# Spare blocks of a graph layer's gather: 13 instead of 4, by byte addresses, from two engines' queues

## The chip, the cores and the metric

One core of a Trainium2 chip runs the kernel. The metric is device time in microseconds of one execution. The engines here are TensorE (PE; PEld is its weight load), VectorE (DVE), ScalarE (ACT), GpSimd (POOL) and SyncE (SP); each takes its instructions in order and waits on semaphores that others count up. SyncE, ScalarE and GpSimd can also issue DMAs.

## The reference

The layer adds to `x` (12500 nodes, 64 features) a message-passing term over 412500 edges. Each edge carries 32 attributes.

```python
h = maximum(layernorm(x), 0)
h0 = attr @ W0 + b0
g = gelu(gelu(h0) @ W1 + b1) @ W2 + b2
score = (h0 + g) @ W3 + b3            # one row of 64 per edge
msg = h[src] * score                  # a row of h fetched by the edge's source
wV = segment_sum(msg, dst) / maximum(count(dst), 1)
out = x + wV @ Wo + bo
```

The edges are sorted by destination; the sources are in no order, so `h[src]` is one fetch of 256 bytes per edge.

## The kernel before, in words

The edges are cut into 403 blocks of 1024 (8 tiles of 128). A first stage computes `h`, writes it to HBM (`h_rows`), finds each block's least and greatest destination, and folds the last three weights into two (`w_gelu`, `w_attr`). Then every block passes these steps, each on the engine named:

- SyncE loads the edge attributes, two blocks at a time (`load_attr`, L269), into a ring of eight blocks (`IN_RING`). The load of blocks b + 7 and b + 8 waits for the score of block b. Every eight blocks it loads their source numbers (`load_idx`, L260).
- GpSimd fetches the rows of `h` with eight indirect DMAs a block (`gather`, L377), 128 rows each, into a ring of 16 blocks (`G_RING`). It waits until the slot's last message is done, and until the score of eight blocks back (`LAG`) is done.
- TensorE runs `first` (L510, attributes to h0), `second` (L518), `last` (L524 to L533, the score) and `sums` (L544, L551, the sum of messages by destination within a window of 64 nodes, through a one-hot matrix). Its order in a step is `second(b)`, `first(b+2)`, `sums(b-3)`, `last(b-1)`.
- ScalarE runs two GELUs a block, `gelu_first` (L437) and `gelu_second` (L443), in the order `gelu_second(b)`, `gelu_first(b+2)`.
- VectorE makes the one-hot matrix (L728), the message (L745, score times fetched row) and adds the window to the accumulator (L844 to L855).

A few blocks are *spare blocks*: GpSimd skips them, and their 1024 rows are fetched one by one by SyncE, each as a DMA of one row, into one of two buffers of their own (`spare`, `SPARE_BUFS`). Before, each 81st block is one, 4 in all. `ahead(b)` (L329) is SyncE's work for block b: first `spare_rows(b)`, which issues as many rows as keep SyncE at 14 rows a block (`SPARE_ROWS`), 8 behind one load of their 8 source numbers into registers (L313, L317), then on each second block the wait for the score and the attribute load. So the rows stand ahead of the attribute loads in SyncE's queue. The message of a spare block waits for all its rows instead of for a ring slot. The last row of the fourth spare block is issued long before the kernel ends, and from there SyncE has only attributes and source numbers to load.

At the end, from block 391 on, the accumulated sums are projected (L586), divided by the counts and added to `x`.

Of the kernel before, what the change touches and what calls it, by code (L numbers as in the profile page):

```python
# [22 lines left out]
I32 = mybir.dt.int32  # L23
# [5 lines left out]
P = 128  # L29
N = 12500  # L30
D = 64
# [17 lines left out]
EPS = 1e-5  # L49

G_RING = 16
PERIOD = 5 * G_RING + 1
SPARES = NB // PERIOD
SPARE_BUFS = 2
SPARE_ROWS = 14
IDX_GROUP = 8
IDX_GROUPS = 4
LAG = 8
# [22 lines left out]
def edge_gated_layer(nc, x, edges, src, dst, dst_rows, weights, out):  # L81

    with ExitStack() as ctx:
# [47 lines left out]
        g1 = sb("g1", [P, 2, HALF])  # L131
        rows = sb("rows", [P, G_RING, TILES, D])
        spare = sb("spare", [P, SPARE_BUFS, TILES, D])
        spare_idx = sb("spare_idx", [P, SPARES, TILES], I32)

        rows_i = rows[:, G_RING // 2:G_RING, :, :].rearrange("p (c k) t d -> p c (k t d)", c=CHUNKS
                                                             ).bitcast(I32)
# [49 lines left out]
        idx_in = [sem(f"idx_in{q}") for q in range(IDX_GROUPS)]  # L187
        gathered = [sem(f"gathered{s}") for s in range(G_RING)]
        spare_idx_in = sem("spare_idx_in")
        spare_in = [sem(f"spare_in{k}") for k in range(SPARES)]  # L190
        h0_done = sem("h0_done")
        g1_done = sem("g1_done")
# [48 lines left out]

        def is_spare(s):

            return s % PERIOD == PERIOD - 1 and s // PERIOD < SPARES

        def place(b):

            return b - min(b // PERIOD, SPARES)

        def tiles_of(b):  # L250
            return LAST_TILES if isinstance(b, int) and b == NB - 1 else TILES
# [4 lines left out]
        @block.sync  # L256
        def _(sp):
            def load_idx(group, part, n=IDX_GROUP):

                sp.dma_start(idx[:, part, 0:n, :],  # L260
                             src[bass.ds(group * IDX_GROUP, n), :, :].rearrange("b p t -> p b t")
                             ).then_inc(idx_in[part], 16)

            def load_attr(b):

                n, half = min(2, NB - b), b // 2 % (IN_RING // 2)
                halves = edges[b:b + n, :, :, :].rearrange("o g f (j c) -> j (g f) o c", j=2)
                for j in range(2):
                    sp.dma_start(attr[j * 2 * DE:(j + 1) * 2 * DE, half * 2:half * 2 + n, :, :  # L269
                                      ].rearrange("p o k e -> p o (k e)"), halves[j]  # L270
                                 ).then_inc(attr_in[half], 16)

            load_idx(0, 0)
            for c in range(LN_STEPS):
                cols = slice(c * LN_ROWS, (c + 1) * LN_ROWS)
                for p0, p1 in ((0, SPLIT), (SPLIT, NP)):
                    sp.dma_start(xs[p0:p1, cols, :], x_nodes[p0:p1, cols, :]).then_inc(x_in[c], 16)
            for c in range(CHUNKS):
                n = len(range(c, NB, CHUNKS))
                for p0, p1 in ((0, SPLIT_BOUNDS), (SPLIT_BOUNDS, n)):  # L280
                    sp.dma_start(rows_i[p0:p1, c, :],
                                 dst_rows[c + p0 * CHUNKS:c + (p1 - 1) * CHUNKS + 1:CHUNKS, :]
                                 ).then_inc(rows_in[c], 16)
            sp.dma_start(wp[:, :], weights).then_inc(weights_in, 16)
            load_attr(0)
            load_idx(1, 1)
            sp.dma_start(dst_i[:, :, :], dst).then_inc(dst_in, 16)
            for b in range(2, IN_RING, 2):
                load_attr(b)
            for part in range(2, IDX_GROUPS):  # L290
                load_idx(part, part)
            sp.dma_start(x_late[:, :, :], x[N_EARLY:N, :].rearrange("(t p) d -> p t d", p=NP)
                         ).then_inc(x_late_in, 16)

            sp.wait_ge(bounds_step, 1 + 2 * CHUNKS)
            sp.dma_start(bounds_dram.rearrange("m (p c) -> p m c", p=P), bounds[:, :, :]
                         ).then_inc(bounds_out, 16)
            sp.wait_ge(bounds_out, 16)
            sp.dma_start(base_b[:, :], bounds_dram[0:1, 0:NB].broadcast_to([P, NB])
                         ).then_inc(base_in, 16)  # L300
            sp.dma_start(top[:, :], bounds_dram[1:2, 0:NB]).then_inc(base_in, 16)

            sp.dma_start(spare_idx[:, :, :],
                         src[PERIOD - 1:SPARES * PERIOD:PERIOD, :, :].rearrange("k p t -> p k t")
                         ).then_inc(spare_idx_in, 16)
            sp.wait_ge(spare_idx_in, 16)
            sp.wait_ge(h_out, 32 * LN_STEPS)

            def spare_part(k, p):

                if p == 0 and k >= SPARE_BUFS:
                    sp.wait_ge(msg_done, (k - SPARE_BUFS + 1) * PERIOD)
                _, nodes = nc.values_load_multi_w_load_instructions(  # L313
                    spare_idx[p:p + 1, k, :], engines=(mybir.EngineType.SP,), min_val=0, max_val=N - 1,
                    skip_runtime_bounds_check_because="a source is a node, and the DMA checks its bounds")
                for t in range(TILES):
                    sp.dma_start(spare[p:p + 1, k % SPARE_BUFS, t, :], h_dram[bass.ds(nodes[t], 1), :]  # L317
                                 ).then_inc(spare_in[k], 16)

            parts = [(k, p) for k in range(SPARES) for p in range(P)]  # L320
            spare_done = [0]

            def spare_rows(b):

                while spare_done[0] < len(parts) and (spare_done[0] + 1) * TILES <= (b + 1) * SPARE_ROWS:
                    spare_part(*parts[spare_done[0]])
                    spare_done[0] += 1

            def ahead(b, s):  # L329

                spare_rows(b)
                if b % 2 == 1 and b + IN_RING - 1 < NB:
                    sp.wait_ge(score_done, b + 1)
                    load_attr(b + IN_RING - 1)

            GROUPS = -(-NB // IDX_GROUP)

            def group_ahead(group, part, n=IDX_GROUP):

                for u in range(IDX_GROUP):  # L340
                    ahead(group * IDX_GROUP + u, group * IDX_GROUP + u)

                sp.wait_ge(msg_done, group * IDX_GROUP + IDX_GROUP)
                load_idx(group + IDX_GROUPS, part, n)

            for group in range(GROUPS - IDX_GROUPS):
                group_ahead(group, group % IDX_GROUPS,
                            min(IDX_GROUP, NB - (group + IDX_GROUPS) * IDX_GROUP))
            for b in range((GROUPS - IDX_GROUPS) * IDX_GROUP, NB - IN_RING + 1):
                ahead(b, b)  # L350

            for half in range(2):
                k0, k1 = half * len(groups) // 2, (half + 1) * len(groups) // 2
                c0, c1 = groups[k0][0], sum(groups[k1 - 1])
                sp.wait_ge(y_ready, k1)
                sp.dma_start(y_nodes[:, c0:c1, :], ln_y[:, c0:c1, :]).then_inc(y_out, 16)
            sp.wait_ge(y_ready, len(groups) + 1)
            sp.dma_start(out[N_EARLY:N, :].rearrange("(t p) d -> p t d", p=NP), y_late[:, :, :]
                         ).then_inc(y_out, 16)
            sp.wait_ge(y_out, 16 * 3)  # L360
            sp.wait_ge(h_out, 32 * LN_STEPS)
# [46 lines left out]
        def _(act):  # L408
# [71 lines left out]
            gelu_first(2, 2)  # L480
            gelu_first(3, 3)
            act.wait_ge(w_last_ready, 7)
            for b in range(2, NB):
                gelu_second(b, b)
                if b + 2 < NB:
                    gelu_first(b + 2, b + 2)


        @block.tensor
# [171 lines left out]
        def _(dve):  # L661
# [70 lines left out]
            def message(b, s):  # L732
# [3 lines left out]
                if is_spare(s):  # L736
                    k = s // PERIOD
                    dve.wait_ge(spare_in[k], 16 * BLOCK)
                    near = spare[:, k % SPARE_BUFS, :, :]
                else:  # L740
                    slot = place(s) % G_RING
                    used = uses(b - min(s // PERIOD, SPARES), G_RING) - 1
                    dve.wait_ge(gathered[slot], used * 16 * TILES + 16 * n)
                    near = rows[:, slot, 0:n, :]
                dve.tensor_tensor(msg[:, s % 2, 0:n, :],  # L745
# [39 lines left out]

            dve.wait_ge(base_in, 32)
            chained(dve.tensor_tensor(span[:, :], top[:, :], base_b[0:1, :], ALU.subtract))
            chained(dve.tensor_reduce(widest[:, :], span[:, :], AX_X, ALU.max))  # L790
# [141 lines left out]
            with dve.Else():  # L932
                for k in range(BIAS_STEPS):
                    bias_residual(k, 0)
                bias_late(0)
                wide(0, 0)
                for k in range(SPARES):
                    spare_block = (k + 1) * PERIOD - 1
                    blocks_loop(dve, max(1, k * PERIOD), spare_block, G_RING, wide)
                    wide(spare_block, spare_block)  # L940
                blocks_loop(dve, SPARES * PERIOD, NB, G_RING, wide)
                dve.sem_inc(acc_done, 1)
                output_early()

# [58 lines left out]
```

## Time and profile before

| | us |
|---|---|
| median of 3 runs | 5500.03 |
| lowest, highest | 5457.58, 5553.89 |
| the profiled execution | 5537.57 |
| its span, first to last instruction | 5535.7 |
| busy in it: TensorE, its weight load, GpSimd | 3160.6, 2097.8, 3018.6 |
| busy in it: VectorE, ScalarE | 1074.9, 573.3 |

No engine is busy for more than 57% of the span. SyncE's work is all sequencing (register operations and DMA issues), which doesn't count as busy; it is read from its queue's lines, where they stand as SPq. "issue" in the chain and in the waits is time in which an engine waited for nothing that the profile shows.

### The profile page before, as it was taken

How to read it: one execution, taken by the hardware profiler on the slowest of the kernel's cores; microseconds unless marked ns; L12 is line 12 of the kernel's file. 1: busy time of each engine (PE TensorE's matmuls, PEld its weight loads, DVE VectorE, ACT ScalarE, POOL GpSimd, SP SyncE). 2: the span in 40 equal slices, each digit the busy share in tenths (PEclk: the TensorE clock that was granted, in tenths of full speed). 3: DMA queues.
4: the chain of work that ended last, by engine and by line, in shares of the span. 5: the costliest groups of instructions: out<-in, count | busy, mean ns of one | idle time of the engine just before them, and what ended most of it. 6: DMA issues, size and time to landing. Idle time of an engine off the chain costs nothing.

```text
span 5535.7 us, 47545 instructions
## 1 busy us (share of the span) xinstructions
PE 3160.6 (57%) x12308; PEld 2097.8 (38%) x12309; DVE 1074.9 (19%) x2563; ACT 573.3 (10%) x838; POOL 3018.6 (55%) x3196
## 2 busy tenths in 40 slices
PE   3645556555545546464545555654554677667667
PEld 1433334333333324343323333333333444444446
DVE  5111111111111111111111111111111222222123
ACT  2100001000010001010100000000100111111110
POOL 6544555545454555545555555555554666666662
PEclk8766767667777767677766767776666877777777
DMA  4111111111111111111111111111111111111111
GB/s 107 29 28 27 27 29 30 28 28 27 29 28 29 27 29 29 27 29 29 29 26 28 29 28 30 28 28 29 29 27 28 37 34 34 34 35 34 35 34 34
DMA packets 225168, 175.55 MB, mean 32 GB/s; under 512 B 120316, under 2 KB 172029, under 8 KB 224616
## 3 DMA queue, kind: packets, MB, share of 16 engines
q0 software_dynamic: 102112, 104.77, 10.7%
q1 hardware_dynamic: 122256, 65.99, 4.6%
q10 hardware_dynamic: 616, 3.20, 0.1%
q14 instruction: 174, 1.43, 0.1%
q8 instruction: 10, 0.16, 0.0%
HBM read 167.30 MB, written 6.40 MB: 31 GB/s over the span
## 4 chain that ended last, share of the span: by engine, by line
SPq 45%; issue 37%; PE 15%; DVE 1%; another core or an unknown queue 1%; DMA 0%; ACT 0%; DVEq 0%
SPq L317 36%; SPq L313 6%; SPq L269 3%; PE ps_wb L544 1%; PE ps_sa L529 1%; PE ps_sb L533 1%; PE ps_sb L529 1%; PE ps_sb L524 1%; PE ps_sa L533 1%; PE ps_wa L544 1%; PE ps_h0a L510 1%; PE ps_sa L524 1%; PE ps_h1a L518 1%; PE ps_h1b L518 1%
## 5 line engine op out<-in xcount | busy, mean ns | idle before, releaser
L377 POOL DMA_INDIRECT rows<-h_rows,idx x3143 | 2972.7, 946 | 2449.6 <-DVE msg L745 1266.3
L510 PE MATMUL ps_h0a<-attr,w_in 128*128 128x256 f32 x808 | 325.7, 536 | 1730.3 <-DMA attr<-in_edges 1649.1
L510 PEld LDWEIGHTS ps_h0a<-attr,w_in 128*128 128x128 f32 x808 | 197.2, 261 | 1921.8 <-DMA attr<-in_edges 1757.1
L844 DVE TENSOR_REDUCE cnt_new<-ps_wb 1x64 f32<-1x256 f32 x201 | 84.9, 422 | 2579.8 <-PE ps_wb L551 1515.2
L544 PE MATMUL ps_wa<-ln_sq,msg 128*128 128x128 f32 x1616 | 282.6, 297 | 269.1 <-issue 268.1
L544 PEld LDWEIGHTS ps_wa<-ln_sq,msg 128*128 128x128 f32 x1616 | 249.4, 206 | 309.8 <-issue 299.7
L544 PE MATMUL ps_wb<-ln_sq,msg 128*128 128x128 f32 x1608 | 311.1, 348 | 77.7 <-issue 76.5
L544 PEld LDWEIGHTS ps_wb<-ln_sq,msg 128*128 128x128 f32 x1608 | 308.7, 264 | 113.8 <-issue 91.3
L443 ACT ACTIVATE g<-ps_h1a,wp 128x512 f32<-128x512 f32 x202 | 138.9, 688 | 1766.2 <-remote 1231.2
L745 DVE TENSOR_TENSOR msg<-ps_sa,rows 128x512 f32<-128x512 f32 x200 | 138.1, 690 | 881.5 <-remote 734.1
L437 ACT ACTIVATE g<-ps_h0a,wp 128x512 f32<-128x512 f32 x202 | 138.6, 686 | 1608.2 <-PE ps_h0a L510 1266.9
L529 PE MATMUL ps_sa<-w_attr,attr 128*128 128x256 f32 x808 | 280.2, 470 | 39.7 <-issue 38.8
L443 ACT ACTIVATE g<-ps_h1b,wp 128x512 f32<-128x512 f32 x201 | 138.3, 688 | 1388.7 <-remote 651.7
L533 PE MATMUL ps_sb<-w_gelu,g 128*128 128x128 f32 x1608 | 261.9, 310 | 34.0 <-issue 33.5
L533 PE MATMUL ps_sa<-w_gelu,g 128*128 128x128 f32 x1616 | 266.5, 315 | 25.8 <-issue 24.2
L533 PEld LDWEIGHTS ps_sa<-w_gelu,g 128*128 128x128 f32 x1616 | 262.6, 229 | 48.1 <-issue 32.6
L533 PEld LDWEIGHTS ps_sb<-w_gelu,g 128*128 128x128 f32 x1608 | 257.8, 226 | 57.1 <-issue 41.0
L524 PE MATMUL ps_sa<-b_last,wp 1*128 1x512 f32 x404 | 269.6, 747 | 16.5 <-issue 16.4
L529 PE MATMUL ps_sb<-w_attr,attr 128*128 128x256 f32 x804 | 272.5, 467 | 5.3 <-issue 5.2
L524 PE MATMUL ps_sb<-b_last,wp 1*128 1x512 f32 x402 | 272.2, 761 | 3.1 <-issue 3.1
L518 PE MATMUL ps_h1b<-g,wp 128*128 128x512 f32 x402 | 241.8, 686 | 53.2 <-ACT g L437 47.1
L529 PEld LDWEIGHTS ps_sa<-w_attr,attr 128*128 128x128 f32 x808 | 161.2, 220 | 249.9 <-issue 235.0
(96 smaller groups left out, 2482.7 us busy)
## 6 DMA issues: line engine op xcount, KB each, us to landing
spare<-h_rows SPq DMA_DIRECT2D x4096, 0.2 KB
attr<-in_edges SPq DMA_DIRECT2D x402, 128.0 KB
rows<-h_rows,idx POOLq DMA_INDIRECT x3143
xs<-in_x SPq DMA_DIRECT2D x4, 700.0 KB
h_rows<-ln_d ACTq DMA_DIRECT2D x4, 700.0 KB
dst_i<-in_dst SPq DMA_DIRECT2D x1, 1612.0 KB
idx<-in_src SPq DMA_DIRECT2D x50, 32.0 KB
rows<-in_dst_rows SPq DMA_DIRECT2D x4, 384.0 KB
```

What stands on the lines that cost most here:

```text
L269: sp.dma_start(attr[j * 2 * DE:(j + 1) * 2 * DE, half * 2:half * 2 + n, :, :].rearrange("p o k e -> p o (k e)"), halves[j]).then_inc(attr_ ...
L313: _, nodes = nc.values_load_multi_w_load_instructions(spare_idx[p:p + 1, k, :], engines=(mybir.EngineType.SP,), min_val=0, max_val=N - 1, ...
L317: sp.dma_start(spare[p:p + 1, k % SPARE_BUFS, t, :], h_dram[bass.ds(nodes[t], 1), :]).then_inc(spare_in[k], 16)
L377: pool.indirect_dma_start(rows[:, slot, t, :], None, table, bass.IndirectOffsetOnAxis(ap=idx[:, part, at, t:t + 1], axis=0),).then_inc(gat ...
L437: act.activation(g1[:, s % 2, :], ps_h0[s % 2][:, :], ACT.Gelu, bias=b0).then_inc(g1_done, 1)
L443: act.activation(g2[:, s % 2, :], ps_h1[s % 2][:, :], ACT.Gelu, bias=wp[:, C_B1:C_B1 + 1]).then_inc(g2_done, 1)
L510: mm = pe.matmul(ps_h0[s % 2][:, j * 2 * P:(j + 1) * 2 * P], w_in[:, j, :], attr[:, s % IN_RING, :, :].rearrange("p k e -> p (k e)"), star ...
L518: pe.matmul(ps_h1[s % 2][:, :], w1, g1[:, s % 2, :], start=True, stop=True).then_inc(h1_done, 1)
L524: pe.matmul(ps_s[s % 2][:, :], one_row.to_broadcast([1, P]), b_last[0:1, :, :].rearrange("p t d -> p (t d)"), start=True, stop=False, skip ...
L529: pe.matmul(four, attr[:, s % IN_RING, k, :], w_attr[:, :].rearrange("p (j c) -> p j c", j=2), start=False, stop=False, skip_group_check=True)
L533: mm = pe.matmul(ps_s[s % 2][:, j * 2 * D:(j + 1) * 2 * D], g2[:, s % 2, j * P:(j + 1) * P], w_gelu[:, :], start=False, stop=(j == TILES / ...
L544: pe.matmul(window[0:m * D, 0:m * WIN], msg[:, s % 2, t:t + m, :].rearrange("p t d -> p (t d)"), hot[:, k, t:t + m, :].rearrange("p t n -> ...
```

## The change

Thirteen blocks are spare instead of 4: each 31st, the first being block 29. Their rows are no longer SyncE's alone. A spare block's 1024 rows are cut into 32 parts of 32 rows (`PARTS`, `LOADED`); SyncE fetches the first 19 parts (608 rows), at 20 rows a block, and ScalarE the other 13 (416 rows), 7 rows behind each GELU from block 2 on. One load puts 32 values into registers instead of 8. The values are no longer node numbers but byte addresses: VectorE multiplies the table of sources by 256 once, ahead of the plan, and the DMA takes its row from a view of `h_rows` as bytes. SyncE and ScalarE wait for that multiply (`spare_at_ready`) before their first row. The table of sources comes by 13 small DMAs instead of one. In the other path of the kernel, for a block that spans more than 64 nodes and not taken with these inputs, a loop is written out.

```diff
-PERIOD = 5 * G_RING + 1
-SPARES = NB // PERIOD
+PERIOD = 31
+SPARE_AT = PERIOD - 2
+SPARES = len(range(SPARE_AT, NB, PERIOD))
 SPARE_BUFS = 2
-SPARE_ROWS = 14
+LOADED = 32
+PARTS = BLOCK // LOADED
+Q = LOADED // TILES
+SP_PARTS = 19
+SP_ROWS = 20
+ACT_ROWS = 7
+ROW_BYTES = 4 * D
...
+        h_bytes = h_dram.rearrange("n d -> (n d)").bitcast(mybir.dt.uint8)
+        spare_bytes = spare[:, :, :, :].bitcast(mybir.dt.uint8)
...
-            def spare_part(k, p):
-                if p == 0 and k >= SPARE_BUFS:
-                    sp.wait_ge(msg_done, (k - SPARE_BUFS + 1) * PERIOD)
-                _, nodes = nc.values_load_multi_w_load_instructions(
-                    spare_idx[p:p + 1, k, :], engines=(mybir.EngineType.SP,), min_val=0, max_val=N - 1,
...
-                for t in range(TILES):
-                    sp.dma_start(spare[p:p + 1, k % SPARE_BUFS, t, :], h_dram[bass.ds(nodes[t], 1), :]
-                                 ).then_inc(spare_in[k], 16)
+            def spare_part(k, q):
+                if q == 0 and k >= SPARE_BUFS:
+                    sp.wait_ge(msg_done, (k - SPARE_BUFS) * PERIOD + SPARE_AT + 1)
+                _, at = nc.values_load_multi_w_load_instructions(
+                    spare_idx[q:q + 1, k, :], engines=(mybir.EngineType.SP,),
+                    min_val=0, max_val=(N - 1) * ROW_BYTES,
...
+                for r in range(LOADED):
+                    p, t = q * Q + r // TILES, r % TILES
+                    sp.dma_start(spare_bytes[p:p + 1, k % SPARE_BUFS, t, :],
+                                 h_bytes[bass.ds(at[r], ROW_BYTES)].unsqueeze(0)).then_inc(spare_in[k], 16)
...
-                while spare_done[0] < len(parts) and (spare_done[0] + 1) * TILES <= (b + 1) * SPARE_ROWS:
+                while parts_done[0] < len(parts) and (parts_done[0] + 1) * LOADED <= (b + 2) * SP_ROWS:
...
+            act.wait_ge(spare_at_ready, 1)
+            act.wait_ge(h_out, 32 * LN_STEPS)
+            rows_ahead = [(k, q, r) for k in range(SPARES) for q in range(SP_PARTS, PARTS) for r in range(LOADED)]
...
+            def spare_rows(first_row):
+                for k, q, r in rows_ahead[first_row:first_row + ACT_ROWS]:
+                    if r == 0:
...
+                        _, at[:] = nc.values_load_multi_w_load_instructions(
...
+                    act.dma_start(spare_bytes[p:p + 1, k % SPARE_BUFS, t, :],
+                                  h_bytes[bass.ds(at[r], ROW_BYTES)].unsqueeze(0)).then_inc(spare_in[k], 16)
             for b in range(2, NB):
                 gelu_second(b, b)
+                spare_rows((b - 2) * 2 * ACT_ROWS)
                 if b + 2 < NB:
                     gelu_first(b + 2, b + 2)
+                spare_rows((b - 2) * 2 * ACT_ROWS + ACT_ROWS)
...
+            dve.wait_ge(spare_idx_in, 16 * SPARES)
+            dve.tensor_scalar(spare_idx[:, :, :], spare_idx[:, :, :], ROW_BYTES, None, ALU.mult
+                              ).then_inc(spare_at_ready, 1)
             dve.wait_ge(base_in, 32)
```

## Rows read from the trace of the kernel before

**Rows 1.** Stage view: stretch, its length, then each engine's busy us (instructions).

```profile
0.00:300.00 300.00, 137.48 (x474) 86.06 (x476) 98.58 (x163) 55.16 (x68) 174.58 (x189) 0.74 0.28 65
300.00:4280.00 3980.00, 2134.65 (x8386) 1419.54 (x8385) 680.34 (x1676) 377.09 (x559) 2095.88 (x2216) 0.71 0.14 28
4280.00:4300.00 20.00, 20.00 (x81) 13.62 (x80) 4.92 (x12) 3.44 (x5) 7.64 (x9) 0.78 0.18 39
4300.00:5400.00 1100.00, 763.71 (x2887) 495.07 (x2885) 239.91 (x581) 126.73 (x190) 714.38 (x756) 0.75 0.17 34
5400.00:5536.00 136.00, 104.77 (x486) 83.55 (x486) 51.11 (x132) 10.90 (x16) 26.11 (x28) 0.71 0.14 34
```

**Rows 2.** SyncE's row line: min/median/max ns, first and last start.

```profile
L317 SPq FUSED_REGOPS  x4096: 1/37/1397, 57.4 to 4281.2; - x196
L317 SPq MOVE spare<-h_rows x4096: 1/29/1407, 57.7 to 4281.3; - x196
L317 SPq DMA_DIRECT2D spare<-h_rows x4096: 1/225/1399, 59.1 to 4281.4; - x196
```

**Rows 3.** The chain that ended last, whole span: shares by engine and by line.

```profile
SPq 45%; issue 37%; PE 15%; DVE 1%; another core or an unknown queue 1%; DMA 0%; ACT 0%; DVEq 0%
SPq L317 36%; SPq L313 6%; SPq L269 3%; PE ps_wb L544 1%; PE ps_sa L529 1%; PE ps_sb L533 1%; PE ps_sb L529 1%; PE ps_sb L524 1%; PE ps_sa L533 1%; PE ps_wa L544 1%; PE ps_h0a L510 1%; PE ps_sa L524 1%; PE ps_h1a L518 1%; PE ps_h1b L518 1%
```

**Rows 4.** Waits, whole span: total us, times, longest us.

```profile
PE ps_h0a L510 <- DMA attr<-in_edges: 1649.1, 103, 35.4
POOL rows L377 <- DVE msg L745: 1266.3, 152, 51.5
```

**Rows 5.** GpSimd's gather line, and its idle time put down to "issue".

```profile
L377 POOL DMA_INDIRECT rows<-h_rows,idx x3143: 941/947/962, 63.6 to 5484.6; - x197
...
  issue: 916.4, 2954
```

**Rows 6.** Register loads of SyncE and VectorE, and the attribute issue, by line.

```profile
L313 SPq TENSOR_LOAD <-spare_idx x512: 1/783/994, 56.7 to 4277.3; - x171
...
L860 DVEq TENSOR_LOAD <-base_b x403: 299/304/920, 113.3 to 5526.5; - x135
...
L269 SPq DMA_DIRECT2D attr<-in_edges x404: 1/602/1095, 8.7 to 5489.1; - x135
```

**Rows 7.** SyncE's timeline, two stretches: start us, us, merged issues.

```profile
2315.64 29.50 SPq L317 DMA_DIRECT2D spare<-h_rows  x18
...
2353.90 11.36 SPq L317 DMA_DIRECT2D spare<-h_rows  x24
```

**Rows 8.** Stage view of the same two stretches, columns as in rows 1.

```profile
2315.60:2345.30 29.70, 6.22 (x31) 3.95 (x29) 4.82 (x12) 2.54 (x5) 22.68 (x24) 0.68 0.14 26
2345.30:2365.70 20.40, 10.82 (x30) 7.41 (x31) 2.45 (x6) 0.69 (x1) 0.06 (x2) 0.50 0.05 15
```

**Rows 9.** Pieces of the chain, 2758 to 2810 us: start us, us, what.

```profile
2763.36 0.69 SPq L317
...
2767.63 0.70 SPq L313
2768.33 0.70 issue
```

**Rows 10.** Stage view of two stretches without SyncE's rows, columns as in rows 1.

```profile
4993.00:5007.00 14.00, 13.31 (x62) 9.15 (x60) 2.46 (x6) 1.77 (x3) 10.65 (x12) 0.92 0.19 38
5007.00:5024.00 17.00, 4.80 (x13) 3.15 (x14) 0.13 (x1) 0.69 (x1) 9.77 (x11) 0.56 0.12 21
```

**Rows 11.** VectorE's timeline ahead of the plan: start us, us.

```profile
101.98 1.22 DVE L720 SCALAR_TENSOR_TENSOR rows<-ln_d,ps_wa 128x1024 f32<-128x1024 f32 x1
103.12 0.56 DVE L789 TENSOR_TENSOR span<-top,base_b 1x403 int32<-1x403 int32 x1
```

**Rows 12.** ScalarE's timeline: the first GELU of block 8.

```profile
152.30 0.69 ACT L437 ACTIVATE g<-ps_h0a,wp 128x512 f32<-128x512 f32 x1 [4.98 <-PE ps_h0b L510]
```

More of the change, by code:

```diff
@@ L133, in edge_gated_layer @@
         spare = sb("spare", [P, SPARE_BUFS, TILES, D])
-        spare_idx = sb("spare_idx", [P, SPARES, TILES], I32)
+        spare_idx = sb("spare_idx", [PARTS, SPARES, LOADED], I32)
         rows_i = rows[:, G_RING // 2:G_RING, :, :].rearrange("p (c k) t d -> p c (k t d)", c=CHUNKS
@@ L189, in edge_gated_layer @@
         spare_idx_in = sem("spare_idx_in")
+        spare_at_ready = sem("spare_at_ready")
         spare_in = [sem(f"spare_in{k}") for k in range(SPARES)]
@@ L242, in is_spare @@
         def is_spare(s):
-            return s % PERIOD == PERIOD - 1 and s // PERIOD < SPARES
+            return s % PERIOD == SPARE_AT
         def place(b):
-            return b - min(b // PERIOD, SPARES)
+            return b - (b + PERIOD - 1 - SPARE_AT) // PERIOD
+        h_bytes = h_dram.rearrange("n d -> (n d)").bitcast(mybir.dt.uint8)
+        spare_bytes = spare[:, :, :, :].bitcast(mybir.dt.uint8)
         def tiles_of(b):
@@ L293, in _ @@
                          ).then_inc(x_late_in, 16)
+            for k in range(SPARES):
+                sp.dma_start(spare_idx[:, k, :],
+                             src[k * PERIOD + SPARE_AT, :, :].rearrange("(q r) t -> q (r t)", r=Q)
+                             ).then_inc(spare_idx_in, 16)
             sp.wait_ge(bounds_step, 1 + 2 * CHUNKS)
@@ L301, in _ @@
             sp.dma_start(top[:, :], bounds_dram[1:2, 0:NB]).then_inc(base_in, 16)
[L303 to L306, printed above, removed]
+            sp.wait_ge(spare_at_ready, 1)
             sp.wait_ge(h_out, 32 * LN_STEPS)
-            def spare_part(k, p):
-                if p == 0 and k >= SPARE_BUFS:
-                    sp.wait_ge(msg_done, (k - SPARE_BUFS + 1) * PERIOD)
-                _, nodes = nc.values_load_multi_w_load_instructions(
-                    spare_idx[p:p + 1, k, :], engines=(mybir.EngineType.SP,), min_val=0, max_val=N - 1,
-                    skip_runtime_bounds_check_because="a source is a node, and the DMA checks its bounds")
-                for t in range(TILES):
-                    sp.dma_start(spare[p:p + 1, k % SPARE_BUFS, t, :], h_dram[bass.ds(nodes[t], 1), :]
-                                 ).then_inc(spare_in[k], 16)
@@ L320, in _ @@
-            parts = [(k, p) for k in range(SPARES) for p in range(P)]
-            spare_done = [0]
+            def spare_part(k, q):
[4 more added lines that the diff above has]
+                    min_val=0, max_val=(N - 1) * ROW_BYTES,
+                    skip_runtime_bounds_check_because="a source is a node, and the DMA checks its bounds")
+                for r in range(LOADED):
+                    p, t = q * Q + r // TILES, r % TILES
+                    sp.dma_start(spare_bytes[p:p + 1, k % SPARE_BUFS, t, :],
+                                 h_bytes[bass.ds(at[r], ROW_BYTES)].unsqueeze(0)).then_inc(spare_in[k], 16)
@@ L323, in spare_rows @@
+            parts = [(k, q) for k in range(SPARES) for q in range(SP_PARTS)]
+            parts_done = [0]
             def spare_rows(b):
-                while spare_done[0] < len(parts) and (spare_done[0] + 1) * TILES <= (b + 1) * SPARE_ROWS:
-                    spare_part(*parts[spare_done[0]])
-                    spare_done[0] += 1
+                while parts_done[0] < len(parts) and (parts_done[0] + 1) * LOADED <= (b + 2) * SP_ROWS:
+                    spare_part(*parts[parts_done[0]])
+                    parts_done[0] += 1
@@ L482, in _ @@
             act.wait_ge(w_last_ready, 7)
+            act.wait_ge(spare_at_ready, 1)
+            act.wait_ge(h_out, 32 * LN_STEPS)
+            rows_ahead = [(k, q, r) for k in range(SPARES) for q in range(SP_PARTS, PARTS) for r in range(LOADED)]
+            at = []
+            def spare_rows(first_row):
+                for k, q, r in rows_ahead[first_row:first_row + ACT_ROWS]:
+                    if r == 0:
+                        if q == SP_PARTS and k >= SPARE_BUFS:
+                            act.wait_ge(msg_done, (k - SPARE_BUFS) * PERIOD + SPARE_AT + 1)
+                        _, at[:] = nc.values_load_multi_w_load_instructions(
+                            spare_idx[q:q + 1, k, :], engines=(mybir.EngineType.Activation,),
+                            min_val=0, max_val=(N - 1) * ROW_BYTES,
+                            skip_runtime_bounds_check_because="a source is a node, and the DMA checks its bounds")
+                    p, t = q * Q + r // TILES, r % TILES
+                    act.dma_start(spare_bytes[p:p + 1, k % SPARE_BUFS, t, :],
+                                  h_bytes[bass.ds(at[r], ROW_BYTES)].unsqueeze(0)).then_inc(spare_in[k], 16)
             for b in range(2, NB):
                 gelu_second(b, b)
+                spare_rows((b - 2) * 2 * ACT_ROWS)
                 if b + 2 < NB:
                     gelu_first(b + 2, b + 2)
+                spare_rows((b - 2) * 2 * ACT_ROWS + ACT_ROWS)
         @block.tensor
@@ L741, in message @@
                     slot = place(s) % G_RING
-                    used = uses(b - min(s // PERIOD, SPARES), G_RING) - 1
+                    used = uses(place(b), G_RING) - 1
                     dve.wait_ge(gathered[slot], used * 16 * TILES + 16 * n)
@@ L936, in _ @@
                 wide(0, 0)
[L937 to L941, printed above, removed]
+                for b in range(1, NB):
+                    wide(b, b)
                 dve.sem_inc(acc_done, 1)
```

## The prediction

> **What bounds the kernel now.** I read the profile by stages first, because the kernel has two. ScalarE runs two GELUs per block, so the ScalarE counts of the stage view give the pace: 559 / 2 = 279.5 blocks in 3980 us, 14.24 us a block, while SyncE fetches spare rows, and 190 / 2 = 95 blocks in 1100 us, 11.58 us a block, once it has fetched the last one [rows 1]. The stage that has the extra help is the slower one. So the next thing to see is what SyncE does in it: its first row is issued at 57.4 us and the last at 4281.2 us, 4096 rows in 4223.8 us or 1.031 us a row with everything that comes between [rows 2]; 14 rows a block at that price are 14.4 us, the whole pace. The chain that ended last says the same: SyncE's queue has 45% of the span, its row line 36% and its index load 6%, and "issue" another 37% [rows 3]. The waits show how this reaches the arithmetic: TensorE stood 1649 us for edge attributes that SyncE issues behind the rows, and GpSimd 1266 us for messages that free its ring [rows 4]. GpSimd's gathers are what a spare block saves, but a block of them is 8 x 1.26 = 10.0 us (0.947 us each and 916.4 / 2954 = 0.31 us between two), below both paces [rows 5].
>
> Why a row costs a microsecond is the heart of the case. A row is three instructions, FUSED_REGOPS, MOVE and the DMA, of 37, 29 and 225 ns in the median, each with a maximum of 1.4 us [rows 2]. With GpSimd idle (0.06 us busy in 20.4 us), 24 rows take 11.36 us; less the two loads of 0.783 us among them, 0.41 us a row. While GpSimd gathers without a break (22.68 us of 29.70, which with 0.31 us between two is all of it) only 18 rows come in 29.5 us, 1.64 us a row [rows 6 to 8]. Inside such a burst the chain goes in steps of 0.70 us, whatever the instruction: now the row line, now the load, now "issue" [rows 9]. TensorE shows it without any row as well: in the last stage, in one run of gathers, 62 matmul records in 14 us and then 13 in 17 us [rows 10]. So when gathers run on, an engine gets through about one instruction per 0.70 us; it is the number of instructions that then counts, not their length.
>
> **The change, part by part.** I cost a pair of blocks, since attributes come in pairs.
>
> SyncE before, unhindered: 28 rows x 0.41 + 3.5 loads x 0.783 + 2 attribute issues x 0.602 = 11.5 + 2.7 + 1.2 = 15.4 us [rows 6, 7]; the pair takes 28.5 us. In instructions: 28 x 3 + 3.5 + 2 = 89.5.
>
> SyncE after: 40 rows a pair. *Byte addresses*: the source number is multiplied on VectorE once, so I take the FUSED_REGOPS to go and the MOVE, which the trace names with the DMA's own tiles, to stay: of the 0.41 us, 0.291 are the three durations and 0.12 the hand-overs, 0.04 each, so a row falls to 0.41 - 0.037 - 0.04 = 0.333 us. No row shows the new form: if nothing goes it stays at 0.41, if the MOVE goes too it is 0.264. *32 loaded at once*: 1.25 loads a pair. One value costs VectorE's load 0.304 us, eight cost SyncE 0.783 [rows 6], 0.068 us a value more; 32 by that slope are 2.42 us. The bounds are 0.783 (no dearer) and 3.13 (four of the old loads). Sum: 13.3 + 3.0 + 1.2 = 17.5 us (15.5 to 18.4), and 80 + 1.25 + 2 = 83.25 instructions.
>
> So unhindered work rises to 17.5 / 15.4 = 1.14 and the number of instructions falls to 0.93. Of the pair's 28.5 us, 20 are gathers, in which the count decides, and the rest is the gap, in which time decides; I weigh two thirds to one third: 0.67 x 0.93 + 0.33 x 1.14 = 1.00. The pace stays at 14.2 us a block. By count alone it would be 13.25, by time alone 14.3 to 17.0 (15.5 and 18.4 over 15.4); these are the bounds of the term.
>
> The trace's eight values come at 98 ns each [rows 6]. The Trainium skill (Runtime: NRT & Kernel Launch, Instruction fetch mechanics) puts a bulk register load at about 200 ns a register, against that row; by the page 32 would be 6.4 us, and the whole some 6350 us, as the last rival below works it out from rows.
>
> ScalarE: 14 rows a block, 7 behind each GELU. A pair is 28 x 0.333 + 0.875 x 2.42 = 11.4 us unhindered, and with SyncE's factor 28.5 / 15.4 = 1.85 some 21 us, below 28.4, so it is not the bound by itself. But rows now stand between a finished matmul and its GELU: 2.3 us unhindered, twice a block, and up to 7 x 2 x 0.70 = 9.8 us in a long burst. What hides this is the room between the two paces, 14.2 - 11.58 = 2.6 us a block. Bounds: 0 (TensorE waits for attributes anyway), and 4.6 - 2.6 = 2.0 us a block. I take 0.2, near the lower end, as the attribute wait is the longest of TensorE's [rows 4].
>
> What changes most is how long it lasts. Before, SyncE is through at 4281 us and the other 95 blocks go at 11.58 us. After, 7904 rows on SyncE at 20 a block last until block 394, so all 377 blocks of the measured stages go at the slow pace: 95 x (14.4 - 11.58) = 268 us, plus 282 x 0.2 = 56 us.
>
> Small parts. GpSimd: 9 blocks fewer, 72 gathers x 1.25 = 90 us off an engine that waits 1266 us for messages: nothing on the path. VectorE: one multiply of 32 x 416 integers, near the 0.56 us of the subtraction on 1 x 403, once, ahead of the plan. The 13 index loads replace one, at a time when SyncE waits anyway. SyncE's rows start behind that multiply, at about 104 us instead of 57 [rows 11], but only 32 rows stand ahead of the next attribute load, and block 8, the first to use it, has its first GELU at 152 us [rows 12]: nothing. ScalarE's rows for the first spare block end two blocks behind it (416 rows at 14 a block are 29.7 blocks, begun at block 2): a hiccup of some us, three times, at most 30 us.
>
> **How the numbers follow.** Check on before: 300 + 279.5 x 14.24 + 20 + 95 x 11.58 + 136 = 5536, the span [rows 1]. After: 300 + 377 x 14.4 + 136 = 5865 us, against the profiled execution of 5537.6, which lies 0.7% over the median of 5500 and within its runs (5458 to 5554); I forecast 5850.
>
> **The rivals.**
> *SyncE stops being last (faster).* If a row is one instruction, the pair has 43 instructions, 0.48 of before, and 0.96 of the time: 0.67 x 0.48 + 0.33 x 0.96 = 0.64, 18 us, under the 2 x 11.58 = 23.2 us from which SyncE no longer decides. Then the pace of the last stage, less 2.3% of gathers, 11.3 us: 300 + 377 x 11.3 + 136 = 4700. If it falls part of the way, anything up to 5390. For it: count, not length, rules in bursts. Against it: the MOVE carries the DMA's tiles, and ScalarE's rows load the path of the GELUs. Chance 0.19.
> *Nothing to be told from before* (5390 to 5610): the count rules in the gaps too, 13.25 us a block: 300 + 377 x 13.25 + 136 = 5431, and ScalarE adds a little. Chance 0.12.
> *ScalarE joins the path:* 2.0 us a block more, 14.2 + 2.0 = 16.2: 6543. For it: it waits in order, and a row ahead of a GELU in a burst costs 1.4 us. Chance 0.10.
> *It doesn't do what it says*: the rows keep three instructions. 123 instructions (1.38) and 20.6 us (1.34): 19.4 us a block, 7750. Chance 0.07.
> *A load priced by the register:* 0.098 us each, as eight now cost, makes 3.13 us, 18.4 us a pair and 14.5 us a block, 5900 with no help from ScalarE; a price that rises above this, to twice, makes (13.3 + 7.8 + 1.2) / 15.4 = 1.45, 1.10 in all, 15.7: 6350. Chance 0.05. The page of the skill above is the one that speaks for twice; no row here shows it.
> *My forecast*, SyncE last to the end at 13.7 to 16 us a block, 5610 to 6450: 0.47.
>
> Slower by over 2% (about what a measurement of this kernel can tell from no change) is 0.47 + 0.10 + 0.07 + 0.05 = 0.69. The range leaves out the three-instruction rival and the greater part of the faster one: 5200 to 6650.
>
> **What would show it.** Right: no FUSED_REGOPS at the row lines, a pace near 14.4 us from 300 us to the end with no faster stage, the chain still in SyncE's queue and "issue", TensorE waiting for attributes until the end, and again some 18 to 25 rows in a long burst. ScalarE's GELUs should start within a few us of their matmuls. Wrong: a pace near 11.3 us and attribute waits gone (SyncE no longer last); GELUs that wait on "issue" and a chain through ScalarE's queue (ScalarE on the path); loads of over 3.1 us. The weakest step is the weighing of count against time, for which the trace has one form of row only; the next is that ScalarE's rows, as instructions of one more engine, do not lengthen the slow stretches themselves.

## The result and the profile after

The changed kernel is slower: a median of 5714.04 us in 10 runs (5694.06 to 5739.22) against 5495.85 us in 10 runs of the kernel before; the ratio is 1.0419, 95% interval 1.0379 to 1.0459. Its profiled execution took 5707.6 us, with a span of 5705.7 us. 5865 us had been worked out, and 5850 forecast. Ratios, here and below, compare only runs in the faster of the two states in which executions of a kernel come.

The stage view of the changed kernel, whose first stretch and whose last two answer to [rows 1] (stretch, length, busy us and instructions of TensorE, its weight load, VectorE, ScalarE, GpSimd; then clock, DMA share, GB/s):

```profile
300.00:4280.00 3980.00, 2059.86 (x8553) 1390.41 (x8552) 693.80 (x1709) 391.10 (x569) 2087.72 (x2207) 0.73 0.15 29
4280.00:5400.00 1120.00, 576.63 (x2394) 389.53 (x2393) 195.09 (x480) 109.97 (x160) 582.58 (x616) 0.72 0.14 29
5400.00:5706.00 306.00, 190.93 (x872) 145.18 (x872) 87.88 (x210) 27.28 (x40) 104.97 (x111) 0.72 0.13 31
```

Two GELUs a block: 284.5 blocks in 3980 us are 13.99 us a block, a little less than the 14.24 of before; 80 blocks in 1120 us are 14.0, where before had 11.58. There is no faster stage any more, and that is where the loss comes from: some 95 blocks at 2.4 us more are 230 us, less 280 blocks at 0.25 us less, 70 us. That leaves 160 us, about the 170 us between the two spans. (The medians lie 218 us apart.)

SyncE's and ScalarE's row lines and SyncE's index load (min/median/max ns, first and last start), for [rows 2, 6]:

```profile
L332 SPq MOVE spare<-h_rows x7904: 1/29/1479, 103.6 to 5662.2; - x198
L332 SPq DMA_DIRECT2D spare<-h_rows x7904: 1/225/1408, 103.7 to 5662.2; - x198
L514 ACTq DMA_DIRECT2D spare<-h_rows x5408: 2/235/1408, 110.5 to 5496.8; - x194
...
L326 SPq TENSOR_LOAD <-spare_idx x247: 6/2128/2482, 101.5 to 5645.7; - x124
```

A row is two instructions now, FUSED_REGOPS is gone, and 32 values load in 2.128 us. The chain that ended last, by engine and by line, and behind it the longest waits, for [rows 3, 4]:

```profile
SPq 59%; issue 34%; PE 3%; another core or an unknown queue 2%; DVE 1%; DMA 0%; DVEq 0%
SPq L332 48%; SPq L326 8%; SPq L280 3%; SPq L271 0%; PE ps_h1a L622 0%; PE ps_h1b L622 0%; PE ps_h0a L546 0%; PE ps_wb L580 0%; DMA attr<-in_edges 0%; PE ps_sb L560 0%; PE ps_sb L565 0%; DVE ps_wa L737 0%; DVE ln_var L746 0%; DVE ln_d L739 0%
```

The longest waits (total us, count, longest):

```profile
PE ps_h0a L546 <- DMA attr<-in_edges: 2503.3, 155, 35.9
POOL rows L392 <- DVE msg L781: 1639.9, 259, 52.9
...
ACT g L452 <- issue: 1252.1, 303, 13.9
...
DVE msg L781 <- DMA spare<-h_rows: 125.5, 5, 43.1
```

SyncE's share of the chain rises from 45% to 59%, and TensorE's wait for attributes from 1649 to 2503 us. GpSimd's wait is put down to the message that ended just then, but this isn't the one that frees its place in the ring. At each of its pauses of over 1 us, before and after, the message 16 ring blocks back had ended 90 us or more earlier. It waits for the score of eight blocks back, as e9 and e10 bear out. In its own queue, SyncE waits for a score once in the whole run:

```profile
SPq L280 <- PE ps_sb L569: 28.6, 1, 28.6
```

Between its first row and its last it has no other wait of more than 1.8 us, so its queue is full from the one to the other. The price of a row still depends on GpSimd. Three stretches of SyncE's timeline (start, length, count), the first inside a run of 16 gathers, the other two with GpSimd idle, for [rows 7, 8]:

```profile
2768.74 18.59 SPq L332 DMA_DIRECT2D spare<-h_rows  x19
...
2304.22 7.16 SPq L332 DMA_DIRECT2D spare<-h_rows  x20
...
2315.13 7.70 SPq L332 DMA_DIRECT2D spare<-h_rows  x23
```

The stage view of the first of them and of the stretch that holds the other two:

```profile
2768.90:2788.60 19.70, 6.67 (x32) 4.14 (x30) 4.10 (x11) 1.37 (x2) 15.10 (x16) 0.78 0.14 26
...
2304.60:2322.90 18.30, 8.09 (x31) 5.74 (x32) 2.46 (x6) 0.69 (x1) 0.02 (x1) 0.61 0.06 17
```

With GpSimd idle, 23 rows in 7.70 us are 0.335 us a row and 20 in 7.16 us 0.358; among gathers 19 rows take 18.59 us, 0.98 us a row.

### The profile page after: what moved, and what is told of

Its sections match the earlier page's. It is cut to its first block, busy times and chain, and to the rows that moved or that the text cites. A ratio compares the mean times of both kernels' runs of the same rounds, so it can differ in the third digit from the quotient of the medians.

```text
span 5705.7 us, 61719 instructions
## 1 busy us (share of the span) xinstructions
PE 2965.0 (52%) x12308; PEld 2012.3 (35%) x12309; DVE 1077.2 (19%) x2563; ACT 584.6 (10%) x838; POOL 2950.9 (52%) x3124
## 4 chain that ended last, share of the span: by engine, by line
SPq 59%; issue 34%; PE 3%; another core or an unknown queue 2%; DVE 1%; DMA 0%; DVEq 0%
SPq L332 48%; SPq L326 8%; SPq L280 3%; SPq L271 0%; PE ps_h1a L622 0%; PE ps_h1b L622 0%; PE ps_h0a L546 0%; PE ps_wb L580 0%; DMA attr<-in_edges 0%; PE ps_sb L560 0%; PE ps_sb L565 0%; DVE ps_wa L737 0%; DVE ln_var L746 0%; DVE ln_d L739 0%
## 5 line engine op out<-in xcount | busy, mean ns | idle before, releaser
L392 POOL DMA_INDIRECT rows<-h_rows,idx x3071 | 2905.0, 946 | 2685.3 <-DVE msg L781 1639.9
L546 PE MATMUL ps_h0a<-attr,w_in 128*128 128x256 f32 x808 | 356.0, 585 | 2526.4 <-DMA attr<-in_edges 2503.3
L580 PEld LDWEIGHTS ps_wb<-ln_sq,msg 128*128 128x128 f32 x1608 | 333.2, 288 | 53.9 <-issue 26.0
L565 PE MATMUL ps_sa<-w_attr,attr 128*128 128x256 f32 x808 | 233.8, 411 | 11.2 <-issue 11.1
L565 PEld LDWEIGHTS ps_sb<-w_attr,attr 128*128 128x128 f32 x804 | 161.6, 223 | 211.8 <-issue 194.9
L580 PE MATMUL ps_wa<-ln_sq,msg 128*128 128x128 f32 x1616 | 215.4, 277 | 31.8 <-DVE msg L781 31.8
L580 PEld LDWEIGHTS ps_wa<-ln_sq,msg 128*128 128x128 f32 x1616 | 214.1, 193 | 43.9 <-issue 33.3
L560 PE MATMUL ps_sa<-b_last,wp 1*128 1x512 f32 x404 | 229.2, 646 | 0.2 <-issue 0.2
L569 PE MATMUL ps_sa<-w_gelu,g 128*128 128x128 f32 x1616 | 220.7, 279 | 14.3 <-issue 14.1
L569 PEld LDWEIGHTS ps_sa<-w_gelu,g 128*128 128x128 f32 x1616 | 218.2, 195 | 26.1 <-issue 15.2
```

The source lines that it names most:

```text
L392: pool.indirect_dma_start(rows[:, slot, t, :], None, table, bass.IndirectOffsetOnAxis(ap=idx[:, part, at, t:t + 1], axis=0),).then_inc(gat ...
L546: mm = pe.matmul(ps_h0[s % 2][:, j * 2 * P:(j + 1) * 2 * P], w_in[:, j, :], attr[:, s % IN_RING, :, :].rearrange("p k e -> p (k e)"), star ...
L560: pe.matmul(ps_s[s % 2][:, :], one_row.to_broadcast([1, P]), b_last[0:1, :, :].rearrange("p t d -> p (t d)"), start=True, stop=False, skip ...
L565: pe.matmul(four, attr[:, s % IN_RING, k, :], w_attr[:, :].rearrange("p (j c) -> p j c", j=2), start=False, stop=False, skip_group_check=True)
L569: mm = pe.matmul(ps_s[s % 2][:, j * 2 * D:(j + 1) * 2 * D], g2[:, s % 2, j * P:(j + 1) * P], w_gelu[:, :], start=False, stop=(j == TILES / ...
L580: pe.matmul(window[0:m * D, 0:m * WIN], msg[:, s % 2, t:t + m, :].rearrange("p t d -> p (t d)"), hot[:, k, t:t + m, :].rearrange("p t n -> ...
```

## The experiments

The theory is that SyncE's queue is last, because 20 rows a block take it longer than a block takes anyone else, and that a row takes so long because GpSimd gathers at the same time. The rivals are ScalarE's rows ahead of the GELUs, the order in SyncE's queue, a price that SyncE's own queue sets, and that the gathers themselves are the limit.

### e1: no spare block

The kernel before with `SPARES = 0`, so that `is_spare` is never true; the load of the table of sources goes with it.

```diff
-SPARES = NB // PERIOD
+SPARES = 0
```

> The kernel before without any spare block: GpSimd gathers all 403 blocks, SyncE issues no single row. Theory (SyncE's queue is last, because its rows stand ahead of the attribute loads): every block goes at the pace that before had once its rows were through, 11.6 us, so 300 + 377 x 11.6 + 136 = 4810 us. Rival (the gathers are the limit and spare blocks relieve it): four blocks more to gather, 1% more, some 5550 us.

4823.57 us (4 runs), 0.872 of before (0.864 to 0.880). The chain that ended last has no SyncE in it:

```profile
PE 67%; issue 32%; DVE 1%; another core or an unknown queue 1%; ACT 0%; ACTq 0%; DVEq 0%
```

The stage view from 300 us has 679 GELUs, 11.72 us a block:

```profile
300.00:4280.00 3980.00, 2715.65 (x10208) 1753.15 (x10208) 821.47 (x2035) 451.51 (x679) 2569.46 (x2721) 0.74 0.16 34
```

So the spare blocks cost time, before as well as after, and the gathers that they save are not last. Without them the kernel is faster than both.

### e2: four spare blocks, by byte addresses

One part of the change: 4 blocks and 14 rows a block as before, all on SyncE, with the new row and the load of 32. `spare_rows` counts to `b + 1` again.

```diff
-PERIOD = 31
-SPARE_AT = PERIOD - 2
+PERIOD = 81
+SPARE_AT = PERIOD - 1
-SP_PARTS = 19
-SP_ROWS = 20
+SP_PARTS = PARTS
+SP_ROWS = 14
```

> One part of the change alone: 4 spare blocks, all rows on SyncE at 14 a block as before, but by byte addresses and 32 loaded at once. Theory (SyncE last, a burst passes a fixed number of instructions): 58.9 instructions a pair instead of 89.5 and 12.4 us of work instead of 15.4, about 0.71 of the pair's 28.5 us, so SyncE is through in 20 us and the pace is 11.6: 4810 us. If a burst passes a fixed number of DMAs instead (17.4 rows in 19.7 us, then 0.47 us a row in the gap, as the changed kernel's trace has it), 25 us a pair until block 293: 5030 us. Rival (the form of a row doesn't matter, only that there are 14 a block): 5500 us.

4918.48 us (4 runs), 0.889 of before (0.879 to 0.898), between the first two numbers. The stage view of 300 to 3600 us, in which SyncE fetches its rows, has 547 GELUs, 12.07 us a block against 14.24 before, and the stage behind it 170 in 1000 us, 11.76:

```profile
300.00:3600.00 3300.00, 2156.85 (x8187) 1424.28 (x8186) 661.97 (x1638) 364.85 (x547) 2035.61 (x2156) 0.74 0.16 33
3700.00:4700.00 1000.00, 689.70 (x2572) 443.63 (x2572) 205.84 (x510) 113.16 (x170) 646.42 (x685) 0.74 0.16 34
```

The cheaper row and the load of 32 together are worth 11%. The change spent this, and more, on more rows a block for the whole run.

### e3: without ScalarE's rows

```diff
-rows_ahead = [(k, q, r) for k in range(SPARES) for q ...
+rows_ahead = [(k, q, r) for k in range(SPARE_BUFS) for q ...
```

> The changed kernel, from the third spare block on without ScalarE's 416 rows (they are left out, so those rows of a spare block are old ones). SyncE's 20 rows a block stay. Theory (SyncE last by itself): the pace stays near 14.0 us and the time near 5690 us. Rival (ScalarE's rows, ahead of the GELUs or as more instructions in the slow stretches, make the loss): below 5400 us.

VectorE's wait for a spare block counts the rows that are left. 5661.02 us (one run). From 1000 to 3500 us ScalarE has 364 GELUs, 13.74 us a block; the changed kernel has 360 there, 13.89. The stage view of e3:

```profile
1000.00:3500.00 2500.00, 1413.84 (x5447) 932.32 (x5446) 440.24 (x1087) 243.95 (x364) 1337.94 (x1419) 0.72 0.14 29
```

And of the changed kernel:

```profile
1000.00:3500.00 2500.00, 1298.00 (x5355) 877.50 (x5356) 436.92 (x1075) 246.97 (x360) 1321.84 (x1398) 0.73 0.15 29
```

SyncE alone makes the pace. ScalarE's 14 rows a block add 0.15 us to it, one run against one: 1%, where the changed kernel's own 10 runs differ by 0.8%.

### e4: without SyncE's rows

```diff
-parts = [(k, q) for k in range(SPARES) for q in range(SP_PARTS)]
+parts = [(k, q) for k in range(SPARE_BUFS) for q in range(SP_PARTS)]
```

> The changed kernel, from the third spare block on without SyncE's 608 rows (left out, old ones stand there). ScalarE's 14 rows a block stay. Theory (SyncE last): attributes come early and the pace falls to that of the last stage of before, 11.3 to 11.8 us after the second spare block: 4850 to 5050 us. Rival (ScalarE on the path): the pace stays above 13 us, over 5350 us.

VectorE's wait counts the rows that are left here too. 4922.64 us (one run). The chain that ended last runs through ScalarE's queue now, and the attribute waits are gone from the longest ones:

```profile
ACTq 44%; issue 34%; SPq 11%; PE 5%; ACT 3%; another core or an unknown queue 1%; DVE 1%; DMA 0%; DVEq 0%
```

The stage view of 1000 to 3500 us has 434 GELUs, 11.52 us a block:

```profile
1000.00:3500.00 2500.00, 1711.81 (x6545) 1120.81 (x6544) 526.45 (x1307) 298.01 (x434) 1588.57 (x1682) 0.75 0.16 34
```

With e3 this settles which queue it is: SyncE's rows make 14 us, ScalarE's by themselves fit into 11.5. The rival of ScalarE had a true part, though. Its queue is next in line, only hidden while SyncE is slower.

### e5: the third instruction back

```diff
-sp.dma_start(spare_bytes[p:p + 1, k % SPARE_BUFS, t, :],
-             h_bytes[bass.ds(at[r], ROW_BYTES)].unsqueeze(0)).then_inc(spare_in[k], 16)
+sp.dma_start(spare[p:p + 1, k % SPARE_BUFS, t, :],
+             h_dram[bass.ds(at[r], 1), :]).then_inc(spare_in[k], 16)
```

ScalarE's row likewise, and VectorE multiplies by 1.

> The changed kernel with one part undone: the registers hold node numbers again, so each row, on SyncE and on ScalarE, has its third instruction (FUSED_REGOPS) back; 13 blocks, 20 + 14 rows and 32 at once stay. Theory (in a burst the number of instructions decides, two thirds to one third): 123 instructions a pair against 83, 19.3 us a block, 7700 us. Rival (a burst passes so many DMAs, whatever stands between them): only the gaps grow, by 0.08 us a row, 14.9 us a block, 6050 us.

6572.41 us (one run), between the two. The instruction is back in the row line, and 308 GELUs from 1000 to 3500 us are 16.23 us a block. SyncE's row line, and the stage view:

```profile
L332 SPq FUSED_REGOPS  x7904: 1/37/1407, 103.5 to 6530.5; - x198
```

```profile
1000.00:3500.00 2500.00, 1160.95 (x4610) 783.08 (x4610) 376.05 (x924) 211.61 (x308) 1122.59 (x1191) 0.69 0.12 25
```

One instruction of 37 ns more in each row costs 16.23 - 13.89 = 2.3 us a block, 0.12 us for each of SyncE's 20 rows; with GpSimd idle the two forms differ by 0.41 - 0.335 = 0.075 us. So the byte addresses are worth 15% of the changed kernel.

But the weighing had given 19.3. No other weight mends it: both of its ratios to before, 123 instructions to 89.5 (1.38) and 20.6 us to 15.4 (1.34), lie far above the measured 16.23 / 14.24 = 1.14. SyncE's instructions from 1000 to 3500 us, counted in the three traces within runs of gathers (less than 1 us between two) and outside them, show what does hold:

| | before | changed kernel | e5 |
|---|---|---|---|
| gathers, us a pair of blocks | 19.5 | 18.9 | 18.8 |
| gaps, us a pair | 8.7 | 8.9 | 13.7 |
| among gathers, us per instruction | 0.38 | 0.41 | 0.37 |
| among gathers, us per row, with the loads and attribute issues | 1.25 | 0.89 | 1.17 |
| in the gaps, us per instruction | 0.22 | 0.24 | 0.19 |

Among gathers an instruction costs about the same whatever the row's form, so there the count does decide. The gathers take the same 19 us a pair, though, so about the same number of instructions passes among them, and all that is more falls in the gap, at half the price. The time is thus a sum and not a weighted mean. An estimate from the figures of before: 19.5 / 0.38 = 51 instructions pass among gathers; e5's other 72, at 20.6 / 123 = 0.167 us unhindered, make 12.1 us; the pair takes 31.6 us, 15.8 a block, against 16.23 measured. For the changed kernel the same estimate gives 13.1, against 13.74 in e3.

### e6: one gather instead of eight

```diff
-for t in range(tiles_of(b)):
+for t in range(tiles_of(b) if place(s) < G_RING else 1):
...
-dve.wait_ge(gathered[slot], used * 16 * TILES + 16 * n)
+dve.wait_ge(gathered[slot], 16 * TILES + 16 * used)
```

> The changed kernel, but from the 17th ring block on GpSimd gathers one tile of a block instead of eight (the other seven tiles are old rows). SyncE's and ScalarE's rows stay. Theory (the rows are slow because GpSimd gathers): a row falls to its unhindered 0.33 us, a pair on SyncE to 40 x 0.333 + 1.25 x 2.13 + 1.2 = 17.2 us, 8.6 us a block, 3700 us in all. Rival (SyncE's own queue, or single-row DMAs on one ring, set the price): the pace stays at 14.0 us, 5700 us.

3681.74 us (one run), 18 us from the theory's number. From 1000 to 3500 us there are 568 GELUs, 8.80 us a block:

```profile
1000.00:3500.00 2500.00, 1885.79 (x8536) 1278.95 (x8536) 697.89 (x1706) 390.55 (x568) 259.69 (x275) 0.86 0.08 21
```

The chain of waits of the same run:

```profile
SPq 62%; PE 18%; issue 14%; DMA 4%; DVE 2%; another core or an unknown queue 1%; DVEq 0%
```

It still runs through SyncE's queue, with the same rows, and they fit into 8.8 us. So it is the gathers beside a row that raise its price, and neither SyncE's queue nor single-row DMAs do it by themselves.

### e7: attributes ahead of the rows

```diff
-spare_rows(b)
 if b % 2 == 1 and b + IN_RING - 1 < NB:
     sp.wait_ge(score_done, b + 1)
     load_attr(b + IN_RING - 1)
+spare_rows(b)
```

> The changed kernel with SyncE's work of a block turned round: the wait for the score and the attribute load stand ahead of that block's rows instead of behind them. Theory (the amount of SyncE's work decides, not its order): 14.0 us a block and 5700 us again, within 2%. Rival (the order decides, since the attributes would come in time if they stood first): the attribute waits go and the pace falls towards 11.6 us, under 5200 us.

5841.88 us (one run), 2.2% over the changed kernel, just outside what the theory gave and away from the rival. TensorE waits for attributes as long as in the changed kernel (2503.3 us):

```profile
PE ps_h0a L546 <- DMA attr<-in_edges: 2482.8, 147, 37.5
```

The order is not what holds the attributes back; a queue that is full all the time serves them at its own pace wherever they stand. Why it lost 2% in this one run stays open.

### e8: eight rows a block

```diff
-PERIOD = 31
-SPARE_AT = PERIOD - 2
+PERIOD = 129
+SPARE_AT = PERIOD - 1
-SP_PARTS = 19
-SP_ROWS = 20
+SP_PARTS = PARTS
+SP_ROWS = 8
```

`spare_rows` counts to `b + 1` here too.

> Byte addresses and 32 at once, 3 spare blocks, all on SyncE at 8 rows a block, none on ScalarE: SyncE's pair is 16 rows, some 8 us unhindered, far from last. Theory (rows that SyncE hides still cost what they add to the slow stretches; 14 a block cost 0.45 us a block): 0.2 us a block more than with no spare block, 4890 us, 1% over it. Rival (hidden rows are free, and three blocks less to gather help): 4790 us, 1% under it.

4823.74 us (4 runs), 0.871 of before (0.864 to 0.878): neither. It is e1's time to 0.2 us, each beside its own runs of before. SyncE is out of the chain, at 680 GELUs in 3980 us, 11.71 us a block:

```profile
PE 68%; issue 30%; DVE 1%; another core or an unknown queue 0%; DMA 0%; ACT 0%; SPq 0%; DVEq 0%
```

So 8 rows a block, with three blocks fewer to gather, change nothing that can be seen. A small toll of the hidden rows that the saved gathers just pay back is not ruled out; neither shows. What e2 lost to e1 with 14 rows fits the times at which SyncE was last after all, since the chain of e2 still has SyncE's queue in it:

```profile
SPq 40%; issue 37%; PE 21%; DVE 1%; another core or an unknown queue 0%; ACT 0%; DMA 0%; ACTq 0%; DVEq 0%
```

### e9 and e10: shorter runs of gathers, tried

```diff
-LAG = 8
+LAG = 4      # e10: 2
```

> No spare block, and GpSimd's gathers wait for the score of 4 blocks back instead of 8 (one number changed). With 8 the runs of gathers are 2 or 3 blocks long, 20 to 30 us, with 4.5 us between them. Theory (the slow steps begin some 14 us into an unbroken run, and TensorE is last in them): shorter runs, less of them slow, under 11.2 us a block, 4300 to 4700 us. Rival (GpSimd is simply idle more often, and its 10 us a block are the floor): 4820 us or more.

> The same with the score of 2 blocks back. Theory: runs of one or two blocks, hardly a slow step, but gathers now begin late, so GpSimd's 10 us a block stand in line with the score: 10.5 to 12 us a block, 4400 to 5000 us. Rival (no effect of the length of a run): well over 5000 us, since the gathers lose their lead.

4784.57 us (4 runs), 0.873 of before (0.867 to 0.878), and 4790.03 us (one run). Neither theory is tested, since the edit missed what it was for: from 1000 to 3500 us the runs of gathers are still two or three blocks long, 4.5 and 4.3 us apart, for 4.5 in e1. The traces show why. The first gather of a run starts beside the end of one message, between 3.1 us ahead of it and 0.1 us behind it: that of the block 8 back in e1, 4 back in e9 and 2 back in e10. So it is the wait for the score that ends a run, in all three; a smaller lag moves which score it is, and the scores still come in twos and threes. Whether shorter runs help stays open; nothing here shortened them.

## Why the prediction was right

- *SyncE is last, and stays last to the end.* Shown: its queue has 59% of the chain, e3 keeps the pace without ScalarE's rows, e4 loses it without SyncE's. The second stage of before is gone, as worked out; it was put at 268 us and measures 230.
- *The row.* FUSED_REGOPS went and MOVE stayed; 0.333 us unhindered was worked out, 0.335 and 0.358 measured. The load of 32, 2.42 by the slope, took 2.128, 67 ns a value, so the rival of a load priced by the register (3.13 us and more) is out. (The bounds of the sum, 15.5 to 18.4, held those of the load alone, and not the row's 0.264 and 0.41.) The Trainium skill's some 200 ns a register (Runtime: NRT & Kernel Launch, Instruction fetch mechanics) is three times what this load took; here the measurement decides.
- *The pace.* 14.2 us was worked out for SyncE, and 13.74 measured with SyncE alone (e3); with ScalarE 14.4 was worked out, and 13.99 measured. This 0.4 us over 377 blocks is 155 of the 159 us between 5865 and the span of 5706. So the loss came as described, at half to two thirds of its size: 170 us of 327 between the profiled executions, 218 of 350 between the medians. The step that is not right is the weighing, two thirds by the number of instructions and one third by time. That it came near is partly luck: for this change its two ratios, 0.93 and 1.14, lie on either side of 1, and any weight gives 13.25 to 16.2 us. Where both lie on one side it fails (e5, 19.3 against 16.23); the sum at e5 does better there (15.8) and is about as near here (13.1).
- *One instruction per 0.70 us* is too dear as a mean. The 18 rows of [rows 7] are 54 instructions in 29.5 us, 0.55 us each without the loads, and over the stage it is 0.38 (table at e5). The steps of 0.70 are the long ones. No term of the sum used it.
- *GpSimd's 1266 us* [rows 4] were read as waits for messages that free its ring. They are waits for the score of eight blocks back, as said above. No term rests on it.
- *ScalarE.* 0.2 us a block was taken, between 0 and 2.0, and the difference to e3 is 0.15. The cover named for it, the room under SyncE's pace, is real: take SyncE away and ScalarE's queue has 44% of the chain (e4). One of the signs named for ScalarE on the path did show: its two GELU lines waited 1252.1 and 389.7 us on "issue", against 193.4 and 421.1 before. The chain, which has no ScalarE in it, shows that SyncE hid this.
- *The small parts.* The gathers saved are worth nothing that can be seen (e1, e8). ScalarE's lateness for the first spare blocks was put at 30 us at most; it is some 10 us for the first and nothing after. VectorE did wait 125.5 us for spare rows, 43.1 us for the first block's, but these were SyncE's: of that block ScalarE starts its last row at 484.2 us and SyncE at 516.4. That SyncE's own rows also hold up the messages of spare blocks had no term:

```profile
506.44 10.17 SPq L332 DMA_DIRECT2D spare<-h_rows  x32
...
483.82 4.53 ACTq L514 DMA_DIRECT2D spare<-h_rows  x7
...
517.64 0.69 DVE L781 TENSOR_TENSOR msg<-ps_sb,spare 128x512 f32<-128x512 f32 x1 [43.08 <-DMA spare<-h_rows]
```

- *The faster rival* needed a row of one instruction. Its mechanism is sound where SyncE's work is less: at 14 of the new rows SyncE is nearly hidden (e2), at 8 wholly (e8).

## What to carry to other kernels

Work put on an engine "beside" the bound has to be priced while the bound runs: here a row cost 0.335 us with GpSimd idle and 0.98 us in a run of its gathers, and what looked like spare time on SyncE was none. Look first at whether the stage that has the help is faster than the stage without it; in this profile it never was, and leaving the help out (e1) gained 13%. And where a queue both serves the critical path and does background work, give the background work a rate that leaves the queue idle now and then: at 8 rows a block (e8) it cost nothing that could be seen, though it gained nothing either.

## What the runs showed of the hardware

GpSimd's indirect gathers slow the other engines' instruction streams. SyncE's 40 rows, 1.25 loads and two attribute issues take 28.0 us a pair beside some 16 gathers and 17.6 us beside two (e6). The single steps are often of 0.70 us, whatever the instruction [rows 9], and an engine is hurt by how many instructions it issues (table at e5).

The slowness grows with the length of a run of gathers. Counted from 1000 to 3500 us of before, SyncE starts 4.3 instructions per us in the first 5 us of a run, then 2.6, 1.7 and 1.2 in the next three stretches of 5 us and 0.8 beyond them, against 4.4 in the gaps. So a run of 16 gathers passes more rows, 21, than the longer one of 24 in [rows 7, 8], which passes 18:

```profile
2046.84 17.39 SPq L317 DMA_DIRECT2D spare<-h_rows  x21
...
2047.00:2066.70 19.70, 3.71 (x16) 2.02 (x15) 3.90 (x10) 1.25 (x2) 15.12 (x16) 0.65 0.15 26
```

TensorE shows it too: a run of 24 gathers goes from 4990 to 5020 us, and its records are 62 in the 14 us from 4993 on and then 13 in 17 [rows 10].

What in a gather causes it, these runs don't show. e6 leaves out seven gathers of eight whole, their work on GpSimd and their traffic. The packets that load code are not slower by themselves: in the changed kernel those of the instruction queue (8 KB each) took 0.46 us in the first 10 us of a run and 0.47 in the gaps, in the median. A late start of one would not show in this.
